# A spectral mixing layer whose second DFT stage keeps the table stationary and multiplies in fp32r parts, with the second layer's result transposed

### What does this kernel compute?

```python
b, c, h, w = x.shape                                   # 4, 512, 128, 128
Z = jnp.fft.rfft2(x, axes=(-2, -1), norm='ortho')      # 128 x 65 modes
# 8 blocks of 64 channels; complex weights 64 x 64 per block
hr, hi = _complex_linear(Zr, Zi, w1_real, w1_imag, b1_real, b1_imag)
hr = jax.nn.gelu(hr, approximate=False)
hi = jax.nn.gelu(hi, approximate=False)
yr, yi = _complex_linear(hr, hi, w2_real, w2_imag, b2_real, b2_imag)
yr = _softshrink(yr, 0.01)
yi = _softshrink(yi, 0.01)
# only the modes [:64, :33] take the new values; the others keep Z
y = jnp.fft.irfft2(Zr_out + 1j * Zi_out, s=(h, w), axes=(-2, -1), norm='ortho')
y = jnp.einsum('oc,bchw->bohw', fuse_w, y)
return x + y
```

### What was edited?

The forward part now goes by eight units of 64 channels. The table of the height DFT is split once into fp32r parts (`f_hi`, `f_lo`) and is the stationary operand; the result of `s1` is split into `Y_hi` (ScalarE) and `Y_lo` (VectorE, after ScalarE), and `s2` multiplies 264 columns (four channels, all width frequencies) in three products for the real and three for the imaginary part. One `s2` job takes the 16 channels of two `s1` jobs and comes behind the following pair of `s1` jobs. Its result `Zt` has the height frequencies on the partitions and is transposed (`t`) ahead of the first layer. The second layer has the hidden values stationary, 64 at a time, so its result is transposed already. VectorE adds the bias and cuts to plus or minus 0.01, GpSimd subtracts the cut part (in the last unit VectorE does), and VectorE subtracts the old modes into `V`. The weights are all loaded at the start or early on.

```diff
+    def pair(k, u):
+        return [("s1", 2 * k, u), ("s1", 2 * k + 1, u)] if u < UNITS else []
+
+    def s2(k, u):
+        return [("s2", k, u)] if u < UNITS else []
+
+    jobs = pair(0, 0) + pair(1, 0) + s2(0, 0) + pair(2, 0) + s2(1, 0) + pair(3, 0) + s2(2, 0)
+    for u in range(LAST):
+        back = u // 2 - 1 if u % 2 == 0 and u else None
+
+        def i1(j):
+            return [] if back is None else [("i1", j, back)]
+
+        jobs += pair(0, u + 1) + s2(3, u) + ([("l2", 2, u - 1)] if u else [])
+        jobs += i1(0) + [("t", 0, u), ("t", 1, u)] + pair(1, u + 1) + s2(0, u + 1)
+        jobs += i1(1) + [("t", 2, u), ("l1", 0, u)] + i1(2) + [("l1", 1, u)]
+        jobs += pair(2, u + 1) + s2(1, u + 1) + i1(3) + ([] if back is None else [("i0", 0, back)])
+        jobs += [("l2", 0, u), ("l1", 2, u)] + pair(3, u + 1) + s2(2, u + 1) + [("l2", 1, u)]
+    u = LAST
+    jobs += s2(3, u) + [("l2", 2, u - 1), ("i2", 0, FIRST), ("t", 0, u), ("t", 1, u), ("i2", 1, FIRST), ("t", 2, u), ("l1", 0, u)]
+    jobs += [("i2", 2, FIRST), ("l1", 1, u), ("l2", 0, u), ("l1", 2, u), ("l2", 1, u), ("i1", 0, FIRST), ("l2", 2, u)]
+    jobs += [("mix", 0, FIRST), ("i1", 1, FIRST), ("i1", 2, FIRST), ("i1", 3, FIRST), ("mix_next", 0, FIRST), ("i0", 0, FIRST)]
+    jobs += [("i2", FIRST, FIRST), ("i2", FIRST + 1, FIRST), ("mix", 1, FIRST), ("i2", FIRST + 2, FIRST), ("mix_next", 1, FIRST)]
+    return jobs + [("i2", n, FIRST) for n in range(FIRST + 3, len(AHEAD))]
...
+DVE_STEPS = with_later("l2", "v", lambda job: 0 if job[2] == LAST else 3)
+ACT_STEPS = with_later("i2", "u", lambda job: 0 if job[1] >= FIRST else 2)
...
+        f_hi = sb("f_hi", [P, 2, P], fp32r)
+        f_lo = sb("f_lo", [P, 2, P], fp32r)
...
+        with nc.sbuf_tensor("Y_hi", [P, YB, 2, 2, 4 * KW], fp32r) as Y_hi, nc.sbuf_tensor("Y_lo", [P, YB, 2, 2, 4 * KW], fp32r) as Y_lo:
...
+        with nc.sbuf_tensor("Zt", [P, 2, KW, BS], fp32) as Zt:
...
+                if BEFORE[n] is not None:
+                    evacuated(JOBS[BEFORE[n]])
...
+                        c = i % 4 * KW
                         for h0 in (0, H // 2):
-                            last = mm(bank(n, i // 4)[h0:h0 + H // 2, (i % 4) * SN:(i % 4 + 1) * SN],
-                                      xc[:, q % XB, c0 + i, h0:h0 + H // 2], f_w, start=True, stop=True)
+                            y = bank(n, i // 4)[h0:h0 + H // 2, 0:4 * R2].rearrange("p (r m) -> p r m", r=2)
+                            last = mm(y[:, :, c:c + KW], xc[:, chunk % XB, c0 + i, h0:h0 + H // 2], f_w, start=True, stop=True)
...
-                    wait_for(taken("s1", S1_JOBS // 2 - 1 if cb == 0 and j < 3 else S1_JOBS - 1, cb))
-                    if j == 0 and cb == 0:
+                    for half in range(2):
+                        evacuated(("s1", 2 * j + half, u))
+                    if j == 0 and u == 0:
+                        pe.wait_ge(f_lo_ready, 1)
+                    for half in range(2):
+                        o = bank(n, half)[:, 0:2 * 4 * KW]
+                        for r in range(2):
+                            y_hi, y_lo = [y[:, (2 * j + half) % YB, :, r, :] for y in (Y_hi, Y_lo)]
+                            mm(o, f_hi[:, r, :], y_hi, start=(r == 0), stop=False)
+                            mm(o, f_hi[:, r, :], y_lo, start=False, stop=False)
+                            last = mm(o, f_lo[:, r, :], y_hi, start=False, stop=(r == 1))
+                elif stage == "t":
+
+                    if u == 0 and j == 0:
                         pe.wait_ge(const_in, 16)
-                    g, a = j // 3, j % 3
-                    if cb == 0 and a == 2:
-                        for r in range(2):
-                            last = mm(bank(n, r)[0:BS, 0:KH], Bw_first[:, g, KN, :], f_hr[:, r * KH:(r + 1) * KH], start=True, stop=True)
-                    else:
-                        for i in range(8 if cb == 0 else min(8, KW - 8 * j)):
-                            kw = 16 * a + 2 * i if cb == 0 else 8 * j + i
-                            o = bank(n, i // 4)[:, (i % 4) * P:(i % 4 + 1) * P]
-                            real_only = kw == KN
-                            re = pair(g, kw) if cb == 0 else Bw[:, cb % 2, kw, :]
-                            last = mm(o, re, f_hr, start=True, stop=real_only)
-                            if not real_only:
-                                im = pair(g, KW + kw) if cb == 0 else Bw[:, cb % 2, KW + kw, :]
-                                last = mm(o, im, f_hi, start=False, stop=True)
-                elif stage in ("l1", "l2"):
-
-                    parts = mlp_parts(cb, j)
-                    if stage == "l1":
-                        layer, src = 0, [modes[:, g, chunk * LN:(chunk + 1) * LN] for g, chunk in parts]
-                        wait_for(taken("s2", mlp_input(cb, j), cb))
-                    else:
-                        layer, src = 2, [hid[:, j % 2, i, :] for i in range(2)]
-                        wait_for(taken("l1", j, cb))
+                    evacuated(("s2", CHUNKS - 1, u))
+                    for i in range(T_PAIRS[j]):
+                        kw = min(T_FIRST[j] + 2 * i, KW - 2)
+                        last = nc.tensor.transpose(slot(n)[:, i * P:(i + 1) * P],
+                                                   Zt[:, u % 2, kw:kw + 2, :].rearrange("p m c -> p (m c)"), ident)
+                elif stage == "l1":
+
+                    evacuated(("t", j, u))
                     if j == 0:
-                        pe.wait_ge(wneg_ready, cb + 1)
+                        pe.wait_ge(wneg_ready, u // 2 + 1)
+                    for half in range(2):
+                        k0 = (2 * j + half) * LN
+                        last = mm(bank(n, half)[:, 0:LN], mlp_w[:, u // 2, u % 2, :],
+                                  modes[:, :, :].rearrange("p m k -> p (m k)")[:, k0:k0 + LN], start=True, stop=True)
+                elif stage == "l2":
+
+                    evacuated(("l1", j, u))
+                    for i in range(KC):
+                        for ri in range(2):
+                            last = mm(slot(n, ri * KH, (ri + 1) * KH)[:, i * BS:(i + 1) * BS], hid[:, j % 2, i * KH:(i + 1) * KH],
+                                      mlp_w[:, u // 2, 2 + u % 2, ri * BS:(ri + 1) * BS], start=True, stop=True)
...
-                    copy(bw_out(cb, S1_C * j), s1_out(n, 0), ACT.Copy).then_inc(evac["b_act"], 1)
+                    copy(y_of(Y_hi, j), both(n, 4 * R2), ACT.Copy).then_inc(evac["y_hi"], 1)
...
+                    if u >= 2:
+                        act.wait_ge(v_ready, COUNT["l2", L_JOBS - 1, u - 2])
+                    z = both(n, 8 * KW).rearrange("p b (c m) -> p m b c", m=KW)
+                    zt = Zt[:, u % 2, :, XC * j:XC * (j + 1)].rearrange("p m (b c) -> p m b c", b=2)
+                    copy(zt, z, ACT.Copy).then_inc(evac["z_act"], 1)
...
+                    for r in range(2):
+                        last = copy(modes[r * BS:(r + 1) * BS, kw0:kw0 + 2 * pairs:2, :], z[:, r, 0:pairs, :], ACT.Copy)
...
-                    for i, (g, _) in enumerate(mlp_parts(cb, j)):
-                        last = copy(hid[:, j % 2, i, :], bank(n, i)[:, 0:LN], ACT.Gelu, bias=mlp_b[:, g:g + 1])
-                    last.then_inc(evac["h_act"], 1)
-                elif stage == "l2":
-
-                    step = cb * L_JOBS + j
-                    if step >= 2:
-                        act.wait_ge(d_ready, step - 1)
-                    if j == 0:
-                        act.wait_ge(shrink_b_ready, cb + 1)
-                    for sign in range(2):
-                        for i, (g, _) in enumerate(mlp_parts(cb, j)):
-                            last = copy(shrunk[:, j % 2, sign, i, :], bank(n, i)[:, 0:LN], ACT.Relu, scale=1.0 - 2 * sign,
-                                        bias=shrink_b[:, sign, g:g + 1])
-                    last.then_inc(evac["y_act"], 1)
-                elif stage == "t":
-
-                    if j < T_JOBS - 1:
-                        m, c = 16 * (j // 2), BS * (j % 2)
-                        d = slot(n, 0).rearrange("p (i r c) -> p i r c", r=2, c=BS)
-                        copy(V[0:64, m:m + 16:2, c:c + BS], d[:, :, 0, :], ACT.Copy)
-                        copy(V[64:128, m:m + 16:2, c:c + BS], d[:, :, 1, :], ACT.Copy).then_inc(evac["v_act"], 1)
+                    if COUNT[stage, j, u] > 2:
+                        act.wait_ge(job_done, DONE[[job for job in JOBS if job[0] == "l2"][COUNT[stage, j, u] - 3]])
+                    copy(hid[:, j % 2, :].rearrange("p (b n) -> p b n", b=2), both(n, LN), ACT.Gelu,
+                         bias=bias1[:, u:u + 1]).then_inc(evac["h_act"], 1)
...
-                if stage == "l2":
-
-                    step = cb * L_JOBS + j
-                    dve.wait_ge(evac["y_act"], step + 1)
-                    if cb == 0:
-                        g, chunk = mlp_parts(cb, j)[0]
```

(217 more changed lines are left out.)

279 lines of the change are left out of this document (64 added, 215 removed).

### What did one profiled run look like?

One profiled execution on the slowest core, in us unless ns is written; L12 is line 12 of the kernel. 1 busy time (PEld: TensorE's weight loads), 2 busy tenths in 40 slices (PEclk: granted clock), 3 DMA queues, 4 the chain that ended last, 5 costly groups with the idle time before them and its releaser, 6 DMA issues.

```text
span 476.2 us, 9827 instructions; the slowest of 8 cores (471.4 to 476.2 us)
## 1 busy us (share of the span) xinstructions
PE 446.9 (94%) x3998; PEld 364.9 (77%) x3998; DVE 293.6 (62%) x594; ACT 190.5 (40%) x368; POOL 93.1 (20%) x93
## 2 busy tenths in 40 slices
PE   2599999899999999999898899999999999999996
PEld 2597887688776887768765688888888888888885
DVE  0124536733569355686568687787777777777762
ACT  1127557435686456864596222212211211211210
POOL 2000000000001000000210244344334334334330
PEclk9989999999999999999999999999999999999999
DMA  7994646996457936786122689977777777764113
GB/s 196 298 321 168 246 151 209 298 339 268 158 198 240 339 154 181 264 274 258 48 65 110 206 223 258 314 257 250 257 242 246 261 269 227 237 217 204 80 54 132
DMA packets 49563, 103.76 MB, mean 218 GB/s; under 512 B 3056, under 2 KB 35824, under 8 KB 41584
## 3 DMA queue, kind: packets, MB, share of 16 engines
q1 hardware_dynamic: 49072, 102.08, 65.0%
q0 software_dynamic: 448, 1.06, 0.9%
HBM read 69.58 MB, written 33.55 MB: 217 GB/s over the span
## 4 chain that ended last, share of the span: by engine, by line
PE 80%; DVE 7%; DMA 5%; ACT 5%; issue 1%; SPq 1%; DVEq 0%
PE ps L448 12%; PE ps L446 12%; PE ps L447 12%; PE ps L504 10%; PE ps L471 9%; PE ps L440 6%; PE ps L488 6%; PE ps L491 6%; PE ps L540 5%; DMA xbuf<-xw 4%; ACT shrunk L615 3%; DVE E_lo L703 2%; PE ps L512 1%; DVE modes L695 1%; ACT E_hi L633 1%; DVE modes L693 1%
## 5 line engine op out<-in xcount | busy, mean ns | idle before, releaser
L446 PE MATMUL ps<-u_hi,fuse_hi 128*128 128x512 f32 x256 | 101.5, 396 | 0.5 <-DVE ot_even L749 0.5
L448 PE MATMUL ps<-u_hi,fuse_lo 128*128 128x512 f32 x256 | 101.2, 395 | 0.0
L447 PE MATMUL ps<-u_lo,fuse_hi 128*128 128x512 f32 x256 | 101.1, 395 | 0.0
L471 PE MATMUL ps<-cst,xbuf 128*64 128x66 f32 x2048 | 72.5, 232 | 16.8 <-DMA xbuf<-xw 13.4
L471 PEld LDWEIGHTS ps<-cst,xbuf 128*64 128x64 f32 x2048 | 67.6, 145 | 25.7 <-issue 19.7
L794 POOL TENSOR_TENSOR u_lo<-modes,u_hi 128x512 fp32r<-128x512 f32 x32 | 41.4, 1293 | 87.4 <-ACT u_hi L571 73.1
L794 POOL TENSOR_TENSOR u_lo<-fuse_raw,u_hi 128x512 fp32r<-128x512 f32 x32 | 41.5, 1297 | 82.8 <-ACT u_hi L571 70.5
L448 PEld LDWEIGHTS ps<-u_hi,fuse_lo 128*128 128x128 f32 x256 | 48.4, 189 | 10.7
L446 PEld LDWEIGHTS ps<-u_hi,fuse_hi 128*128 128x128 f32 x256 | 48.3, 189 | 9.2 <-DVE ot_even L749 0.7
L447 PEld LDWEIGHTS ps<-u_lo,fuse_hi 128*128 128x128 f32 x256 | 48.4, 189 | 8.7 <-issue 0.2
L571 ACT ACTIVATE u_hi<-modes 128x512 fp32r<-128x512 f32 x32 | 20.3, 633 | 80.8 <-DVE modes L676 80.8
(11 more groups left out here) (56 smaller groups left out, 518.3 us busy)
## 6 DMA issues: line engine op xcount, KB each, us to landing
xbuf<-xw SPq DMA_DIRECT2D x31, 1024.0 KB, 7.1
et<-spill SPq DMA_DIRECT2D x64, 256.0 KB, 5.5
xbuf<-xp SPq DMA_DIRECT2D x16, 1024.0 KB, 9.5
out<-ot_even SPq DMA_DIRECT2D x8, 1024.0 KB, 7.4
spill<-E_hi SPq DMA_DIRECT2D x14, 512.0 KB, 6.2
spill<-E_lo SPq DMA_DIRECT2D x14, 512.0 KB, 7.4
out<-modes SPq DMA_DIRECT2D x7, 1024.0 KB, 7.4
xbuf<-xw SPq DMA_DIRECT2D x2, 512.0 KB, 7.9
```

Of the source, the lines that this page charges most:

```text
L446: mm(mix_out(o), w_hi, u_hi[m % 2][:, k, :], start=(k == 0), stop=False)
L447: mm(mix_out(o), w_hi, u_lo[m % 2][:, k, :], start=False, stop=False)
L448: return mm(mix_out(o), w_lo, u_hi[m % 2][:, k, :], start=False, stop=(k == CB - 1))
L471: last = mm(bank(n, i // 4)[h0:h0 + H // 2, (i % 4) * SN:(i % 4 + 1) * SN], xc[:, q % XB, c0 + i, h0:h0 + H // 2], f_w, start=True, stop=True)
```

### How long did it take before?

| | |
|---|---|
| time, median of 3 | 475.77 us (475.56 to 476.29) |
| the profiled execution, span | 476.2 us |
| TensorE busy | 446.9 us (94%) |
| VectorE busy | 293.6 us (62%) |
| ScalarE busy | 190.5 us (40%) |
| GpSimd busy | 93.1 us (20%) |
| chain that ended last | TensorE 80%, VectorE 7%, DMA 5%, ScalarE 5% |
| `s1` copy on VectorE (L708), 264 columns, mean | 428 ns, 64 times |
| `s1` copy on ScalarE (L585), 264 columns, mean | 403 ns, 64 times |
| shrinkage on ScalarE (L615), 352 columns, mean | 566 ns, 96 times |
| mean HBM traffic | 218 GB/s |

### Faster or slower?

New time over old: 0.9881, so faster.

Before the kernel took 476.03 us (median of 4 runs beside the changed one), after the change 470.48 us (470.39 to 471.02). The ratio is 0.9881, interval 0.9867 to 0.9895: 5.5 us faster. In some executions of every kernel here the cores of one die or of both show a lower granted clock and the time is 3 to 13% longer; times, ratios and intervals in this document leave these executions out.

A forecast was written before the change was run, and what follows sets the result against it. TensorE was taken to bound the kernel where the change acts. From 475.8 us, 11 less, 2 more, 3 less and 4 more gave 468 us, range 461 to 475, with a chance of 0.83 for faster.

The forecast's parts named there:

- the 4 us that I allowed for new waits: Forward part: 3 us more of waits from VectorE's bursts plus 1 us at the junction to the output stage.
- The second-stage term: Second DFT stage on TensorE: 57 us of fp32 matmuls becomes 45 to 47 us of one-pass matmuls, 11 us fewer.
- The second-layer term: Second layer on TensorE: 48 matmuls, 31 us, become 528 matmuls of 64 by 64, 33 us, 2 us more.
- The start, 3 us less: While TensorE waits for the image, two new second-stage jobs of 1.4 us each fit between arrivals, 3 us fewer.
- The waits for VectorE: First-stage slots are freed by ScalarE then VectorE in turn, and VectorE works in bursts: 3 us more of waits.
- 1 us at the junction to the output stage: Where the forward part meets the output stage, an allowance of 1 us more.
- My strongest counter-case: VectorE's in-order queue holds PSUM slots back 2 us or more in each of eight rounds: 480 us; slower given 0.13.
- The output stage, taken as untouched: Output stage, some 205 us, was claimed to be untouched by the change.

### Why was the prediction right, and which terms were not?

I forecast 468 us (461 to 475) and faster; 470.48 us was measured, 5.5 us faster where the sum had 8. The sign and the mechanism held. That the total came within 2.5 us is in part luck: the second stage gave 3.5 us less than forecast and the output stage cost 2.6 us that I had not counted, while the 4 us that I allowed for new waits did not come.

**The main cause is the fp32r product of the second DFT stage.** With that stage put back to plain fp32 and all else of the change kept, the kernel took 477.65 us, 0.35% more than before the change, and a second-stage job took 1.98 us for 1.66. The rest of the change gains nothing without it. The stationary table alone does not do it either: in plain fp32 the stage took 62.4 us of TensorE, where it took 59.7 before the change.

Where the time went, in us of TensorE. A matmul counts from the start of its record to the start of the next, idle time left out; the numbers are means of the eight cores, worked out from the records of the two profiled executions:

| | before | after | difference |
|---|---|---|---|
| second DFT stage | 59.7 | 52.2 | -7.5 |
| second layer | 30.3 | 34.1 | +3.8 |
| first layer | 30.3 | 31.1 | +0.8 |
| first DFT stage | 69.5 | 67.2 | -2.3 |
| output stage (inverse DFT along the width, mix) | 210.0 | 212.6 | +2.6 |
| idle between the first and the last matmul | 16.8 | 13.2 | -3.6 |
| before the first matmul | 8.5 | 7.7 | -0.7 |

With -0.3 us in what is left this makes -7.2 us, the difference of the mean spans (473.9 and 466.8 us). The timed difference is 5.5 us: the profiled execution before was 1.2 us longer than the mean of 20 others of that kernel, and each row is good to some tenths of a microsecond.

**The second-stage term, 11 us less, was mis-sized; it is 7.5.** I priced the new job by twelve times the distance between matmuls, which gave 45 to 47 us for the stage. That distance was right (0.12 us in the chain), but a job takes 1.66 us, since its first matmul takes 0.32. The extra 0.2 us is the way from the first stage's 64-column matmuls to 128-column ones, and the 32 jobs come to 52.2 us. The side before was too low as well. I took 57 us, though 259 matmuls at my own 0.23 us are 60; it measured 59.7. For the isolated gap of one matmul the Trainium skill, "TensorE: Matmul & The Clock Gate", section "Back-to-back issue gap", gives the columns over 2.4 GHz and 2.5 ns, which by an estimate makes 112.5 ns for 264 columns; the trace shows 122 ns within a job, and the measurement decides.

**The second-layer term, 2 us more, was too small; it is 3.8.** The new shape in blocks of 64 by 64 costs 34.1 us, nearly as I had priced it (33). The 48 wide matmuls before took 30.3 us, where I had 31. A second-layer job takes 1.43 us behind a second-stage job; with the jobs put next to first-stage jobs it took 1.28 us, and the pair behind it 1.87 us for 2.02, which is what borders between tile shapes cost. The kernel with that order still took 473.7 us, by the ratios 2.6 us more, since new waits ate the gain.

**The start, 3 us less, went the right way; it is 4 to 5.** By the end of the fourth pair of first-stage jobs the changed kernel has done two second-stage jobs more (3.3 us) and is there 1.3 us earlier, on the mean of the eight cores; 0.7 of this is a first chunk that came earlier. I had reckoned with idle time filled, and that is the greater part: 5.0 us of it among these jobs became 2.1. Another 1.6 us, in the first-stage jobs themselves, I had not thought of: before, the granted clock was 0.50 for 3.4 to 6.8 us on five of eight cores, behind waits for the image, and on the slowest core the fourth pair took 3.50 us for 2.02; after, it stayed at 1.00. With the first second-stage job held until the fourth chunk of the image had come, the kernel took 474.4 us, by the ratios 3.8 us more, about 2.5 of it at the lower clock. That test stops TensorE for longer than the kernel before did, so it shows the direction and not the exact size.

**The waits for VectorE, 3 us more, and 1 us at the junction to the output stage, did not come.** First-stage slots are now freed by ScalarE (612 ns) and then VectorE (706 ns), but four slots cover that: from 24 to 260 us no first-stage matmul waited for the low part. Waits for other engines in that stretch fell from 9.0 to 7.6 us a core, and pauses for issue took their place (0 to 2.8 us, mean 1.5). Only the last unit, where little else is left to interleave, pays for VectorE's chain: in a run that left out the shrinkage of that unit the stretch to the end of the last inverse stage was 25.7 for 27.7 us. My strongest counter-case, 480 us since VectorE's queue holds the slots back by 2 us in each of eight rounds, failed with it.

**The output stage, taken as untouched, grew by 2.6 us.** Its lines are the same, but the mean distance between mix matmuls went from 230.4 to 230.8 ns up to 233.2 ns on every core. 768 times 2.6 ns is 2.0 us. With the PSUM slots renamed, so that the mix sums lie in the same banks as before, it stayed at 233.1 to 233.2 ns. Where the operands lie in SBUF, or the place in the program, was not tried, and the cause stays open.

### What carries over to other kernels?

Price a job of small matmuls as it stands in the order: the spacing within it, plus the border into and out of another tile shape (0.3 us here each round trip), times the number of jobs, and price the kernel before in the same way. Splitting one long stage into 32 interleaved jobs filled waits at the start here, and bought the borders with it. Two copies of a slot in turn by two engines did no harm here, with four slots; the trouble was where the interleaved work ends, in the last unit. Look at the granted clock behind a wait at the start: what filled the wait here also kept the clock up.

### What did the runs show of the hardware that I had not expected?

TensorE seems to run out of instructions at times. In the changed kernel it stopped in the middle of a second-layer job, whose 44 matmul records take 1.43 us, with nothing that a wait explains:

```profile
168.16 0.55 PE ps L468 x13
168.71 1.88 issue
170.59 1.15 PE ps L468 x31
```

The DMA queues of that core from 168.3 to 169.3 us (packets, MB, share) show a block of instructions on its way beside the image's traffic:

```profile
q1 hardware_dynamic: 29, 0.23, 96.8%
q8 instruction: 1, 0.02, 5.9%
```

Its record ends at 169.26 us, and TensorE goes on 1.33 us later. The pauses from 24 to 260 us came to 0 to 2.8 us a core in the changed kernel, up to 7.8 us in the one with three jobs moved so that second-layer jobs stand next to first-stage jobs, and to none on any core before. In these two kernels 34 pauses are over 0.3 us, on 15 of the 16 cores, and each ends 1.07 to 1.65 us after the record of such a block ends, though the blocks come some ten us apart. That the block is what TensorE waits for is argued from these times; no run changed the loading of instructions alone. The Trainium skill, "Runtime: NRT & Kernel Launch", section "Instruction fetch mechanics", says that instructions come in 16 KiB blocks of 256 and that the cost of crossing from one block to the next is mostly hidden. The 0.02 MB of the block agree, and if these pauses are that cost, here it was not always hidden.

The 2.6 ns between the same mix matmuls in the two kernels, the same on every core, was the second surprise; it is not explained.

The third is the clock behind an idle stretch at the start. In the kernel whose first second-stage job was held back TensorE did nothing from 14.18 to 20.10 us, and from 20 to 22.5 us the granted clock was 0.50: matmuls of 264 columns came 0.22 us apart where they come 0.12 us apart at 1.00.
